# An attention and feed-forward kernel on Trainium2: the instruction lists of the stage around Q rewritten, Q's banks swapped, the norm before Q moved to ScalarE

## The edit

All lists of this stage are written anew. The gate stage's `w_round`, `w_scales` and the first mixing move into them. Heads 0 to 8 stand between the Q pairs, and the transposes of Q's tiles 5, 6 and 7 move behind the scores of heads 11, 14 and 17. Q's transposes and projections swap banks 6 and 7. The norm before Q moves from VectorE to ScalarE, with one more product on GpSimd for its shift. The four copies of Q are issued as two halves, so that one tile's transposes wait for its half alone. All 16 heads of the first tile are transposed by DMA. The column sums of W2, the load of the wide rows and the parts of b1 come later.

```diff
-B_FIRST = 24
+B_FIRST = 36
...
-N_STAT, N_APPLY, N_TR, Q_PROJ = {3: 0, 5: 1, 7: 2}, {4: 0, 6: 1, 8: 2}, {5: 0, 7: 1}, {6: 0, 8: 1}
-Q_TR = {7: 0, 8: 1}
-FIRST = 3
+T_BANK, D_BANK, N_BANK, Q_BANK = 4, 5, 7, 6
+LATE_Q = {11: 5, 14: 6, 17: 7}
+FIRST_ATTENDED = {9: (0, 1), 10: (2, 3), 11: (4,), 12: (5,), 13: (6,)}
+W2_SUMS = 18
...
-    return w % H in ON_TENSOR
+    return w >= H and w % H in ON_TENSOR
...
+    if u < H - 2:
+        return list(FIRST_ATTENDED.get(u, ()))
...
-                if u == H // 2:
-                    sp.wait_ge(q_four, NP)
+                if u == H + 4:
+                    sp.wait_ge(q_tr_sb, T)
                     sp.dma_start(wide, wide_rows.to_broadcast([P, wide.shape[1]])).then_inc(ld_wide, 16)
...
+            def x2_rstd_and_shift(j):
+
+                pool.wait_ge(ln_stats, 2 * NP + j + 1)
+                c = slice(2 * j, 2 * j + 2)
+                link(nc.gpsimd.tensor_scalar(ve[:, 2, c], mv[:, 2, c, 1], EPS, 1.0, ALU.add, ALU.mult))
+                link(nc.gpsimd.tensor_tensor(rstd[:, 2, c], ve[:, 2, c], mhalf[:, 0:2], ALU.pow))
+                for t in (2 * j, 2 * j + 1):
+                    ins = nc.gpsimd.tensor_scalar(nmr[:, t:t + 1], mv[:, 2, t, 0:1], rstd[:, 2, t:t + 1], -1.0,
+                                                  ALU.mult, ALU.mult)
+                ins.then_inc(ln_rstd, 1)
+
+            x2_rstd_and_shift(0)
+            x2_bp(0)
+            x2_rstd_and_shift(1)
+            x2_bp(1)
+            x2_rstd_and_shift(2)
...
-                if u == H:
-                    x2_bp(NP - 1)
+                if u == 1:
+                    x2_rstd_and_shift(3)
+                if u in (H - 4, H):
+                    x2_bp(NP - 2 if u < H else NP - 1)
...
+            def x2_normalise(j):
+                act.wait_ge(ln_rstd, 2 * NP + j + 1)
+                for t in (2 * j, 2 * j + 1):
+                    ins = A(xn[:, t, :], x2[:, t, :], ACT.Identity, bias=nmr[:, t:t + 1], scale=rstd[:, 2, t:t + 1])
+                ins.then_inc(ln_by_act, 1)
...
-                A(q4[j % 2].rearrange("p (a s d) -> p a s d", s=4, d=HD),
-                  ki.rearrange("p (a d) -> p a d", d=HD).unsqueeze(2).to_broadcast([P, 2 * H, 4, HD]),
-                  ACT.Copy).then_inc(q_four, 1)
+                for i in range(2):
+                    A(q4[j % 2][:, F * i:F * i + F].rearrange("p (a s d) -> p a s d", s=4, d=HD),
+                      ki[:, D * i:D * i + D].rearrange("p (a d) -> p a d", d=HD).unsqueeze(2).to_broadcast([P, H, 4, HD]),
+                      ACT.Copy).then_inc(q_four, 1)
...
+            y_round(0)
+            y_round(1)
+            w_round(2)
+            yT_out(0)
+            yT_out(1)
+            w_sums(4)
+            y_round(2)
+            w_round(3)
+            yT_out(2)
+            y_round(3)
+            yT_out(3)
+            w_round(4)
+            x2_normalise(0)
+            y_round(4)
+            n_out(0)
+            y_round(5)
+            yT_out(4)
+            x2_normalise(1)
+            q_copies(0)
+            yT_out(5)
+            n_out(1)
+            y_round(6)
+            qT_out(0)
+            y_round(7)
+            yT_out(6)
+            qT_out(1)
+            q_copies(1)
+            yT_out(7)
+            x2_normalise(2)
+            qT_out(2)
+            attention(0)
+            attention(1)
             n_out(2)
-            q_copies(1)
-            qT_out(2)
+            x2_normalise(3)
+            attention(2)
+            attention(3)
+            attention(4)
             qT_out(3)
+            attention(5)
+            n_out(3)
             q_copies(2)
-            n_out(3)
-            attention(0)
+            attention(6)
+            attention(7)
+            attention(8)
             qT_out(4)
-            qT_out(5)
             q_copies(3)
-            attention(1)
-            qT_out(6)
-            attention(2)
-            qT_out(7)
-            for u in range(FIRST, U + MOVE_LAG):
+            for u in range(9, U + MOVE_LAG):
                 attention(u)
+                if u in LATE_Q:
+                    qT_out(LATE_Q[u])
...
-                    dve.wait_ge(q_four, j)
-                quantise_rows(bank(7), rowv["bq"], 0.25, sq[:, 2 * j:2 * j + 2, :].rearrange("p t h -> p (t h)"),
+                    dve.wait_ge(q_four, 2 * j)
+                quantise_rows(bank(Q_BANK), rowv["bq"], 0.25, sq[:, 2 * j:2 * j + 2, :].rearrange("p t h -> p (t h)"),
...
+            mix(1, 0, 0)
+            mix(1, 0, 1)
+            w_scales(2)
+            w_scales(3)
+            y_scales(0)
+            y_scales(1)
+            mix(1, 1, 0)
+            mix(1, 1, 1)
+            w_clip(2)
+            y_scales(2)
+            down_correction()
+            y_scales(3)
+            y_residual(0)
+            mix(1, 2, 0)
+            mix(1, 2, 1)
+            y_residual(1)
+            x2_statistics(0)
+            w_scales(4)
+            w_clip(3)
+            scale_wp()
+            y_scales(4)
+            y_residual(2)
+            w_clip(4)
+            y_scales(5)
+            y_residual(3)
+            x2_statistics(1)
+            q_quant4(0)
+            y_scales(6)
+            y_residual(4)
+            y_scales(7)
+            q_quant4(1)
+            y_residual(5)
+            x2_statistics(2)
+            y_residual(6)
+            attention(0)
+            attention(1)
             y_residual(7)
             x2_statistics(3)
+            attention(2)
+            attention(3)
+            attention(4)
             q_quant4(2)
-            ln_apply(2, 3, x2)
-            attention(0)
-            attention(1)
+            for u in range(5, 9):
+                attention(u)
             q_quant4(3)
-            attention(2)
-            dve.wait_ge(c2_ps, 1)
-            V.tensor_scalar(corr2[0:1, :], bank(7)[0:1, 0:D], -SHIFT / FP16_UNIT, None, ALU.mult).then_inc(c2_sb, 1)
-            for u in range(FIRST, U + O_LAG):
+            for u in range(9, U + O_LAG):
                 attention(u)
+                if u == W2_SUMS + 1:
+                    w2_correction()
...
+                pe.wait_ge(ln_by_act, NP + j + 1)
+                n_bank_read()
...
+                if u == 0:
+                    pe.wait_ge(q_int, NP)
...
+            pe.wait_ge(g_scaled, 2 * FC)
+            hadamard(0)
+            pe.wait_ge(gu_out, 2 * FC)
+            hadamard(1)
+            pe.wait_ge(w_scale, 4)
+            y_transposes(0)
+            hadamard(2)
+            hadamard(3)
+            y_transposes(1)
+            column_sums(DOWN, D_BANK, c1_ps)
+            y_down(0)
+            w_total(W2, bank(Q_BANK))
+            y_transposes(2)
+            y_down(1)
+            y_transposes(3)
+            hadamard(4)
+            y_down(2)
+            hadamard(5)
+            n_transposes(0)
+            y_down(3)
+            q_project(0)
+            y_transposes(4)
+            hadamard(6)
+            y_transposes(5)
+            n_transposes(1)
+            y_down(4)
+            hadamard(7)
+            q_transposes(0)
+            q_project(1)
+            y_transposes(6)
+            q_transposes(1)
+            y_down(5)
+            y_transposes(7)
+            y_down(6)
+            scores(0)
+            scores(1)
+            q_transposes(2)
             y_down(7)
             n_transposes(2)
+            scores(2)
+            scores(3)
+            scores(4)
             q_project(2)
-            q_transposes(2)
+            scores(5)
             q_transposes(3)
-            for u in range(FIRST):
-                scores(u)
+            scores(6)
+            scores(7)
             n_transposes(3)
+            scores(8)
             q_project(3)
             q_transposes(4)
-            q_transposes(5)
-            scores(3)
-            q_transposes(6)
-            q_transposes(7)
-            scores(4)
-            pe.wait_ge(q_tr_sb, T)
-            pe.wait_ge(q_four, NP)
             pe.wait_ge(wp_set, 1)
-            column_sums(W2, 7, c2_ps)
-            pe.wait_ge(c2_sb, 1)
-            for w in range(FIRST + 2 - TR_LAG):
-                if by_tensor(w):
-                    round_transposes(w)
-            for u in range(FIRST + 2, U + AV_LAG):
+            for u in range(9, U + AV_LAG):
                 if u < U:
                     scores(u)
+                if u in LATE_Q:
+                    q_transposes(LATE_Q[u])
+                if u == W2_SUMS:
+                    pe.wait_ge(q_tr_sb, T)
+                    column_sums(W2, N_BANK, c2_ps)
+                if u == H + ON_TENSOR[0] + TR_LAG:
+                    pe.wait_ge(c2_sb, 1)
                 if u - TR_LAG < U and by_tensor(u - TR_LAG):
```

More of the change, by code:

```diff
@@ L290, in build @@
         pool_link = sem("pool_link")
-        ln_stats, ln_rstd, ln_out, ln1_out = sem("ln_stats"), sem("ln_rstd"), sem("ln_out"), sem("ln1_out")
+        ln_stats, ln_rstd, ln_out, ln_by_act = sem("ln_stats"), sem("ln_rstd"), sem("ln_out"), sem("ln_by_act")
```

(64 more changed lines are left out.)

## The computation

```python
# second block: x + ffn(layernorm(x))
gate = bitlinear(x, w_gate)
up = bitlinear(x, w_up)
intermediate = silu(gate) * up
y = bitlinear(fwht(intermediate), w_down)     # per-token rounding, ternary weights
# third block: x + xattn(layernorm(x), ctx)
q = fq_sym((x @ Wq + bq) * scale, axis=-1)    # per token and head
attn = softmax(einsum('bhqd,bhkd->bhqk', q, k))
attn = fq_unsigned(attn, axis=-1)             # 8 bits, per row
out = einsum('bhqk,bhkd->bhqd', attn, v) @ Wp + bp
```

## The kernel as it stood

| | |
|---|---|
| median of 3 runs | 434.83 us (431.51 to 436.91) |
| profiled execution, its own time | 439.01 us |
| its span in the trace | 437.2 us |
| busy share PE, VectorE (DVE), ScalarE (ACT), GpSimd (POOL) | 72%, 80%, 73%, 28% |
| mean granted TensorE clock | 0.871 |

### Profiler output for the unedited kernel

How to read it: one execution, slowest core, us unless ns; L and a number is a source line. 1 busy time by engine, 2 the same in 40 slices (tenths; PEclk the granted TensorE clock), 3 DMA queues, 4 the chain that set the end, 5 groups by cost and what they waited for, 6 DMA issues and landing times.

```text
span 437.2 us, 7553 instructions
## 1 busy us (share of the span) xinstructions
PE 314.7 (72%) x2629; PEld 191.9 (44%) x2629; DVE 351.8 (80%) x567; ACT 321.3 (73%) x516; POOL 123.1 (28%) x295
## 2 busy tenths in 40 slices
PE   4979986786274885747867776876768675785956
PEld 2655554521163874533434444453434443532433
DVE  4567999289999675754869989998998899869992
ACT  3585689754143364596979998999999999978861
POOL 6242444100010121000123656221312222328320
PEclk9998999597667998995689989699988999999576
DMA  8700022000020001112799999899989995900011
GB/s 279 306 2 2 1 96 97 0 1 0 0 97 0 1 2 18 31 25 48 195 201 160 158 151 169 139 159 143 175 137 147 150 170 106 168 18 1 24 37 36
DMA packets 115638, 39.92 MB, mean 91 GB/s; under 512 B 110480, under 2 KB 114192, under 8 KB 114832
## 3 DMA queue, kind: packets, MB, share of 16 engines
q1 hardware_dynamic: 115168, 38.85, 45.1%
q0 software_dynamic: 144, 0.52, 0.3%
q10 hardware_dynamic: 288, 0.07, 0.1%
HBM read 11.11 MB, written 1.05 MB: 28 GB/s over the span
## 4 chain that ended last, share of the span: by engine, by line
DVE 30%; ACT 23%; PE 23%; issue 17%; POOL 3%; DMA 3%; SPq 0%; ACTq 0%; DVEq 0%; POOLq 0%
ACT rb L886 15%; DVE nm L1346 4%; PE ps L1852 3%; PE ps L1828 2%; DMA stage<-rb 2%; DVE rb L1271 2%; DVE rb L1258 2%; DVE rb L1269 2%; PE ps L1864 2%; PE ps L1748 2%; DVE gs L1249 2%; PE ps L1932 2%; DVE ra L1431 1%; DVE small L1433 1%; DVE st L1003 1%
## 5 line engine op out<-in xcount | busy, mean ns | idle before, releaser
L1346 DVE TENSOR_REDUCE nm<-ps 128x1 f32<-128x1024 f32 x128 | 153.3, 1217 | 15.4 <-PE ps L1852 14.9
L886 ACT ACTIVATE rb<-ps,eb,sq 128x1024 int16<-128x1024 f32 x128 | 153.7, 1213 | 13.3 <-POOL eb L565 12.5
L1852 PE MATMUL ps<-ra,rb 128*128 128x512 bf16 x256 | 86.8, 426 | 41.4 <-ACT rb L886 40.8
L565 POOL TENSOR_SCALAR eb<-nm,sq 128x1 f32<-128x1 f32 x128 | 34.1, 267 | 134.1 <-DVE nm L1346 132.8
L1852 PEld LDWEIGHTS ps<-ra,rb 128*128 128x128 bf16 x256 | 16.1, 101 | 59.7 <-ACT rb L886 57.5
L1877 PEld LDWEIGHTS ps<-ra,tern 128*128 128x128 f16 x624 | 26.4, 99 | 16.2 <-issue 5.0
L1748 PE MATMUL ps<-xqT,tern 128*128 128x512 bf16 x64 | 21.0, 475 | 8.9 <-DVE rb L1258 7.6
L886 ACT ACTIVATION_READ_ACCUMULATOR rb<-ps,eb,sq 128x1 f32 x128 | 26.9, 210 | 0.0
L1877 PE MATMUL ps<-ra,tern 128*128 128x16 f16 x624 | 26.5, 171 | 0.3 <-DMA tern<-rb 0.3
L1864 PEld LDWEIGHTS ps<-idh,rb 128*128 128x128 f16 x256 | 17.8, 105 | 16.6 <-issue 10.5
L1864 PE MATMUL ps<-idh,rb 128*128 128x128 f16 x256 | 21.7, 233 | 4.7 <-issue 2.5
(11 more groups left out here) (224 smaller groups left out, 716.2 us busy)
## 6 DMA issues: line engine op xcount, KB each, us to landing
stage<-w SPq DMA_DIRECT2D x2, 1024.0 KB, 4.8
rb<-ra SPq DMA_DIRECT2D x16, 128.0 KB, 2.9
rb<-wide_rows SPq DMA_DIRECT2D x1, 1536.0 KB, 8.3
xs<-x SPq DMA_DIRECT2D x4, 256.0 KB, 4.0
cx<-ctx_in SPq DMA_DIRECT2D x4, 256.0 KB, 4.4
stage<-w_gate SPq DMA_DIRECT2D x1, 1024.0 KB, 7.3
stage<-w_up SPq DMA_DIRECT2D x1, 1024.0 KB, 10.2
stage<-w_down SPq DMA_DIRECT2D x1, 1024.0 KB, 4.7
```

The source lines that it names most:

```text
L565: nc.gpsimd.tensor_scalar(eb[:, u % 3:u % 3 + 1], nm[:, u % 3:u % 3 + 1], sq[:, t, h:h + 1], LN255, ALU.mult, ALU.add).then_inc(s_bias, 1)
L886: A(esc[u % E_RING], bank(2 * (u % 3), 2), ACT.Exp, bias=eb[:, u % 3:u % 3 + 1], scale=sq[:, t, h:h + 1], accum_out=es[:, t % 2, h:h + 1]) ...
L1346: V.tensor_reduce(nm[:, u % 3:u % 3 + 1], bank(2 * (u % 3), 2), AX.X, ALU.max, negate=True).then_inc(s_max, 1)
L1852: ins = M(bank(2 * (u % 3) + hf), qz[t % 2][:, h // 2, h % 2, :], kT[:, h // 2, 512 * hf:512 * hf + 512], start=True, stop=True)
```

## Timing with the edit

The kernel now needs 3.3% less time.

The changed kernel takes 425.15 us in the median of 4 runs (420.84 to 428.42) against 435.87 us for the kernel before (431.51 to 438.02): a ratio of 0.967 (95% interval 0.960 to 0.975), faster by about 3.3%. The ratio rests on the two of the four runs with the higher clock (0.874 and 0.890, 421.7 us in the mean); the profiled one is of the others: 428.42 us, span 426.6 us, clock 0.859.

What follows compares the result with a forecast made beforehand. The prediction took the order of the lists, no engine, to bound the kernel around Q. 19 us earlier at head 8, less 3 for copies and 6 for transposes, gave 10 us, perhaps 3 more: 422 us, range 412 to 434.

Steps and rivals of the forecast that it cites:

- The gaps were the room: Around Q, 160 to 204 us: no engine bounds; nine heads fit the gaps, head 0 near 174, head 8 19 us earlier.
- The copies behind the heads: On ScalarE after head 8: three tiles' copies of Q still follow and cost about 3 us of the lead.
- The four extra DMA transposes: Four heads go from TensorE to DMA: 1.5 us each where the queue is full, 6 us in all.
- the early start: DMA queue: early transposes fall into an idle queue, which gives back perhaps 3 us.
- the steady heads: Attention heads after the Q stretch: expected to stay as before.
- The tail stays: End of the kernel: expected to stay as before.
- the 10 to 13 us forecast: Gain at the end: 19 - 3 - 6 = 10 us, perhaps 3 more for the queue's earlier start.

## Looking back

### Why the prediction was right

The forecast was 422 us (412 to 434), faster by 3%; measured were 425.15 us against 435.87, a ratio of 0.967 (0.960 to 0.975).

**The main cause** is the place of work in the lists. Nine attention heads now fill the gaps of the Q chain, and Q's last three transposes and the column sums of W2 no longer stand in front of the heads. With the nine heads alone moved back behind Q, the kernel took 430.65 us (ratio 0.986 to the kernel before). With the late transposes and the column sums put in front of them too, it took 438.37 us (ratio 1.006): nothing is left of the gain, though all other parts of the change were in (that kernel also starts its first three heads later than the kernel before). In this nesting each of the two is worth about 2% of the time. Read at the last head, whose exponential starts 16 to 18 us earlier than before in the changed kernel, the place of the nine heads is worth 5 to 7 us and the late place of those transposes and sums another 12.8; but 4.5 of these 12.8 were lost ahead of the work that was moved, 1.8 of them under a lower granted clock. What each is worth without the other was not tried, and neither were the bank swap and the new order of the token tiles by themselves.

**The gaps were the room.** The forecast read that no engine was busy more than two thirds of 160 to 204 us, and that the heads would fit in. They did, in the profiled execution: ScalarE went from 26.4 us busy to 41.2 of those 44. Head 0 was put at 174 us and starts at 174.7; head 8 was put at 192, a lead of 19 us, and starts at 190.1, a lead of 21.1 (a head's lead is the time by which its exponential starts earlier than before).

**The copies behind the heads** were charged 3 us. The lead falls from 21.1 us at head 8 to 17.5 at head 16, by 3.5 us. But 2.8 of these go at head 9, where the copy of Q's tile 4 and the last four-fold copy (1 and 2 us on ScalarE) pass, which the forecast didn't charge by themselves; two of the three late copies (about 1 us each) stand in the rest, and the third in the new wait below. So this term came out near its size by other items than it named.

**The four extra DMA transposes** were charged 6 us, and 3 were given back for the early start. A loss of 6 us, or of 3, isn't seen: from head 16 to the last head the lead falls from 17.5 to 16.05 us, 1.5 in all, and the two waits of the next paragraph (4.1 lost here, 2.7 lost before) make 1.4 of it by themselves. The queue got its first transposes at 176 us in place of 191 and six of them in 10.8 us, so the extra ones may have gone through before it was full; no run shows that alone. What the forecast missed is what the all-DMA tile allows: the column sums can wait until head 18. With two heads of that tile back on TensorE the sums had to come ahead of the first of these heads' moves, ScalarE waited 4.6 us for it, and the kernel took 429.28 us. The price of a single extra transposition stays open.

**A new wait** was not foreseen: the column sums, now at head 18, wait 2.8 us on TensorE for the last copy of Q, and head 19's exponential starts after 3.6 us of idle ScalarE.

```profile
207.86 1.86 PE L1822 MATMUL ps<-tern,one 128*1 128x256 f16 x8 [2.83 <-ACT ra L877]
```

It takes 4.1 us of lead between heads 17 and 19. The kernel before had lost 2.7 us at head 17, by its chain of waits to a DMA transposition. From head 19 on the lead stays between 14.4 and 16.1 us: the steady heads stayed, as forecast.

**"The tail stays"** failed in the profiled runs. Behind the last head lie 56.5 us before and 62.0 in both profiles of the changed kernel. The lists there are the same; TensorE's granted clock is at the lower of its levels (0.50, 1.2 GHz) for some 17 us from the last head on, through the wide products, where before it was at the full 2.4 GHz. Counted in windows of 1 us, the lower level holds for some 45 of the 62.0 us. With the nine heads alone moved back it holds for 39, and 59.1 us lie behind the last head; in three other variants of the changed kernel, with the full clock through the wide products, it holds for 24, and 54.1 us lie there. So this loss belongs to the clock of an execution: it explains why the span is 10.6 us shorter and not 16. The kernel before also has 24 us at the lower level, in other places, and takes 56.5; what these 2.4 us are is open. The Trainium skill, page "TensorE: Matmul & The Clock Gate", Part 1, says that the number of matmuls at the lower clock when a kernel starts differs from run to run of the same kernel. No run here shows that for the tail of one kernel: the changed kernel has 62.0 us both times, and the spread of 54.1 to 62.0 us is between kernels with the same list there. Why both profiles of the changed kernel fell on the low side is not settled.

So the 10 to 13 us forecast met a lead of 16, of which the profiled execution lost 5.4 behind the last head: there the size came out right partly by luck, because an error of 3 to 6 us and one of 5.4 cancelled. What the executions without a trace lost there is not shown.

**The norm on ScalarE and the half copies** brought nothing that can be measured: with both undone the kernel took 427.13 us at a ratio of 0.966 (0.956 to 0.977). Nor did one step of order help alone: in the kernel before, with the first Q transposes moved behind the last token tiles, the time was 439.26 us against 435.61 (ratio 1.010, 1.000 to 1.021), and the same 4.4 us wait on ScalarE's list came back at the next projection.

### What to carry to other kernels

Where all engines have room and the time still goes, draw the lists against each other: independent work that waits behind a serial chain belongs into the chain's gaps, and chain work whose results are needed later belongs behind the first consumers. Move an item on every engine that its chain passes; in the one trial here that left a copy at its place on ScalarE, the same wait came back at the next item. Look at which bank forces an order, and follow the lead item by item (here head by head), since the span mixes it with the clock of the tail.

### What the hardware showed

The same list behind the last head took 54.1 to 62.0 us between profiles, and where it was longest the granted clock was at the lower level through the wide products: 17 matmuls in a window of 4 us at 0.50 against 41 to 44 at 1.00. TensorE's work just ahead doesn't tell the two apart. In the 4 us before the last head's exponential it is the same in the changed kernel, whose clock then fell, and with the nine heads moved back behind Q, whose clock stayed at 1.00 for another 12 us:

```profile
360.61:364.61 4.00, 2.90 (x51) 2.02 (x51) 3.33 (x4) 4.00 (x7) 1.44 (x6) 1.00 0.83 159
365.87:369.87 4.00, 2.90 (x51) 2.02 (x51) 3.32 (x4) 4.00 (x7) 1.44 (x6) 1.00 0.83 160
```

In the changed kernel the clock then stayed at 0.50 from 366 to 381 us, with TensorE busy in all of these 15 us. One kernel's spread over runs, 420.84 to 428.42 us, is of that size.

The activation table load ahead of the first exponential took 1.28 us, and in the changed kernel the exponential began at its end (load at 173.35, exponential at 174.65 us).
